# The search for the experts' capacity and the ranks move from the projection into the attention

## The chip, the core and the metric

One core of a Trainium2 chip runs the kernel. The metric is the device time of one launch in microseconds; the kernel before takes 1368.17 us (median of three runs, 1365.37 to 1374.65). Engines are named as in the profile: PE (TensorE) multiplies, DVE (VectorE), ACT (ScalarE) and POOL (GpSimd) do the rest, SP starts transfers. PE writes PSUM, which POOL cannot read.

## The reference

The input is x of 4 x 1024 x 256, so N = 4096 tokens. Layer 0 is what the change touches:

```
xn = layernorm(x)
q, k, v = xn Wq, xn Wk, xn Wv          (16 heads of 16)
s = causal softmax attention(q, k, v) Wout
probs = softmax(xn router_w.T)          (8 experts), top 2 renormalised
each expert keeps its CAP = 640 heaviest tokens of those that chose it
out = sum over kept choices of weight * (silu(d wg) * (d wu)) wd
x = x + s * silu(out)
```

Layer 1 (a linear recurrence beside a gated feed-forward with integer weights) follows and is not changed. Which tokens an expert keeps is settled by two things: the expert's limit, the CAP-th largest weight, and each kept token's rank, which is its place in the expert's queue in memory.

## The kernel before, in words

Four stages run one after the other, each in a block that every engine ends before the next begins: the projection (`build_project`), the attention (`build_attend`), the experts, and layer 1.

**Projection.** Eight chunks of 512 tokens are normalised, turned and multiplied by the router's matrix. One chain of small DVE operations then makes the softmax, the two choices and the `gate` of every token and expert. Then eight passes (`body`, one a chunk) make q, k and v. In a pass PE makes four products of 512 columns (`query_key`, each 6 matmuls because of split numbers) and four tiles of v (`vps`, each 6 matmuls); ACT writes the high part of q and k, DVE the low part (L573), and SP stores both (L272) and v. The rows of v are stored in pieces of 68 numbers, four transfers a chunk (L276).

The limit is found bit by bit, 30 bits in 32 trials, four trials a pass. In a trial DVE sets a bit (L557), compares all gates with it (L559) and sums along tiles (L563); PE sums over partitions with a matrix of ones (L367, `counted`), and DVE keeps or drops the bit (L578, L580, L582). In PE's order the count of trial m stands between `query_key` m and m + 1. After the last pass DVE and PE make the ranks (L591 to L619) and `g.slots`, the row in the queues for each choice.

**Attention.** There are 16 units: four heads of one of four rows of the batch. A unit is 12 steps, listed in `STEPS`. Each unit needs a stack: split q and k of its heads, `qst` and `kst`, in 12 transfers (L778), four buffers of each. For the softmax's maximum, PE makes 48 row tiles a unit, one or two units ahead (L900, `score`, 4 banks), and DVE reduces them (L1023, L1027). The negated maxima are turned (L907), copied by ACT (L970) and written into `qst` by four transfers (L797). In a step PE makes four transposed score tiles (L940, `scoreT`, 3 banks in rotation), ACT takes the exponential (L988), POOL masks the diagonal in 8 of the 12 steps (L865: steps 0 to 3, 7, 9, 10, 11), and PE multiplies v by the result two steps later (L919). The orders of all engines are written out by hand by `slot`, one call a step. At the start SP and ACT fill the stacks' idle rows with transfers of zeros (L770), load four stacks, and load the first expert's weights (L832). POOL sends each token's row to its place in the queues, 64 indirect transfers (L845): 20 at the attention's start, 44 in the last four units.

Of the kernel before, what the change touches and what calls it, by code (L numbers as in the profile page):

```python
# [26 lines left out]
P = 128  # L27
# [14 lines left out]
TOPK = 2  # L42
# [67 lines left out]
def build_project(nc, g, x, Wq, Wk, Wv, router_w):  # L110
# [6 lines left out]
    with ExitStack() as ctx:  # L117
# [37 lines left out]
        hot = two("hot", [P, NT, E])  # L155
# [5 lines left out]
        limit = sb("limit", [P, E], I32)  # L161
        trial = sb("trial", [P, E], I32)
        bit = sb("bit", [P, E], I32)
        grow = sb("grow", [P, E], I32)
        over = sb("over", [P, E, NT], BF16)
        count = sb("count", [P, E], BF16)
        above = sb("above", [P, E, NT])
        ties = sb("ties", [P, E, NT], BF16)
        need = sb("need", [P, E])
        kept = sb("kept", [P, E, NT], BF16)  # L170
        start = sb("start", [P, E, NT])
        resets = sb("resets", [P, E, NT])
        slot = sb("slot", [P, E, NT])
        base = sb("base", [P, E, 1])
        ones = sb("ones", [P, P], BF16)
        before = sb("before", [P, P], BF16)
# [4 lines left out]
        counted = psum("counted", [P, E])  # L181

        ranked, tiles = qk[0][:, 0:E * NT], qk[1][:, 0:E * NT]
# [4 lines left out]
        tally = sem("p_tally")  # L188
# [22 lines left out]
        cut = sem("p_cut")  # L211
# [7 lines left out]
        trial_done = sem("trial_done")  # L219
        trial_step = sem("trial_step")  # L220
        count_done = sem("count_done")
        prefix_in = sem("prefix_in")
        prefix_done = sem("prefix_done")
# [23 lines left out]
        with nc.Block() as block:  # L247
            @block.sync
            def _(sp):
# [17 lines left out]
                for i in range(0, B):  # L267
                    for s in range(2):
# [6 lines left out]
                        for q in range(QUADS):  # L275
                            sp.dma_start(g.v_rows[bass.ds(i * QUADS + q, 1), :, s * TPC:(s + 1) * TPC, :].rearrange(  # L276
                                "o p t c -> p (o t) c"),
                                vrow[s][:, :, 4 * q:4 * q + 4, :].rearrange("p t h c -> p t (h c)")).then_inc(stored[s], 16)
                for s in range(2):
                    sp.wait_ge(stored[s], PRIME + 16 * B * (MC + QUADS))  # L280
# [163 lines left out]
            def _(dve):  # L444
# [70 lines left out]
                def over_tiles(t):  # L515
                    return t[:, :].unsqueeze(2).broadcast_to([P, E, NT])
# [156 lines left out]
def build_attend(nc, g, wg, wu):  # L673
# [3 lines left out]
    with ExitStack() as ctx:  # L677
# [104 lines left out]
        with nc.Block() as block:  # L782
# [55 lines left out]
            def _(pool):  # L838
# [43 lines left out]
                for n in range(EARLY):  # L882
                    send(n)
# [1137 lines left out]
```

## Time and profile before

| | before |
|---|---|
| median of three runs | 1368.17 us |
| profiled execution | 1363.68 us |
| its span | 1361.9 us |
| busy, PE / DVE / ACT / POOL | 1201.5 / 987.7 / 686.5 / 312.8 us |
| routing chain, from 53 us on | ends at 64.6 us |
| first `query_key` to the attention's first transfer | 53.5 to 170.2 us |
| first row tile, first `scoreT` | 194.8, 231.1 us |
| units, one behind the other | 26.87 us each |
| last copy of the attention's output | 668.4 us |

The first five lines are of the whole execution; the rest are places in it, in microseconds from the span's start. Only the stretch up to 670 us is touched by the change. A busy share says little here, since the stages have different limits; the waits inside each stage tell which engine sets its length.

### The profile page before, as it was taken

How to read it: one execution, taken by the hardware profiler on the slowest of the kernel's cores; microseconds unless marked ns; L12 is line 12 of the kernel's file. 1: busy time of each engine (PE TensorE's matmuls, PEld its weight loads, DVE VectorE, ACT ScalarE, POOL GpSimd, SP SyncE). 2: the span in 40 equal slices, each digit the busy share in tenths (PEclk: the TensorE clock that was granted, in tenths of full speed). 3: DMA queues.
4: the chain of work that ended last, by engine and by line, in shares of the span. 5: the costliest groups of instructions: out<-in, count | busy, mean ns of one | idle time of the engine just before them, and what ended most of it. 6: DMA issues, size and time to landing. Idle time of an engine off the chain costs nothing. (4 is left out here: it accounts for less than half of the span.)

```text
span 1361.9 us, 22892 instructions
## 1 busy us (share of the span) xinstructions
PE 1201.5 (88%) x8035; PEld 895.2 (66%) x8035; DVE 987.7 (73%) x2494; ACT 686.5 (50%) x1430; POOL 312.8 (23%) x351
## 2 busy tenths in 40 slices
PE   6787528999999999989698999999988789999997
PEld 6666414333333333334298999999988768888886
DVE  7789828999999999984055565555663578888874
ACT  3333201777887778787554554454534433333332
POOL 0022060111211221487100000000040544444110
PEclk9999855999999999999899999999999889999999
DMA  8079898254464355411236234532440612222100
GB/s 302 12 201 229 188 170 217 42 92 66 81 97 79 66 92 91 90 53 57 78 113 213 84 111 167 178 121 78 163 139 30 192 31 67 70 70 68 37 17 31
DMA packets 101043, 145.85 MB, mean 107 GB/s; under 512 B 29972, under 2 KB 65750, under 8 KB 100704
## 3 DMA queue, kind: packets, MB, share of 16 engines
q1 hardware_dynamic: 93760, 128.90, 36.5%
q0 software_dynamic: 6144, 13.65, 3.9%
q10 hardware_dynamic: 1024, 1.84, 0.9%
q8 instruction: 64, 1.05, 0.3%
q14 instruction: 51, 0.42, 0.1%
HBM read 94.51 MB, written 52.30 MB: 108 GB/s over the span
## 5 line engine op out<-in xcount | busy, mean ns | idle before, releaser
L988 ACT ACTIVATE probs<-scoreT 128x512 f32<-128x512 f32 (+3 forms) x768 | 327.8, 496 | 100.6 <-PE scoreT L940 91.2
L900 PE MATMUL score<-kst,qst 62*128 62x512 f32 (+2 forms) x768 | 259.7, 427 | 32.0 <-DMA vst<-v_rows 30.7
L1023 DVE CUSTOM_DVE_ANT_0 score<-score,queue 128x128 f32<-128x128 f32 (+3 forms) x512 | 241.3, 508 | 44.1 <-PE score L900 42.8
L940 PEld LDWEIGHTS scoreT<-qst,kst 64*128 64x128 f32 x768 | 126.9, 186 | 214.7 <-ACT probs L988 201.0
L940 PE MATMUL scoreT<-qst,kst 64*128 64x512 f32 (+2 forms) x768 | 245.2, 410 | 23.8 <-ACT probs L988 19.3
L1027 DVE TENSOR_REDUCE rowmax<-score 128x1 f32<-128x512 f32 x256 | 172.8, 685 | 14.9 <-PE score L900 13.4
L919 PE MATMUL outps<-probs,vst 128*17 128x512 f32 (+3 forms) x1536 | 162.0, 494 | 5.4 <-POOL probs L865 2.1
L900 PEld LDWEIGHTS score<-kst,qst 62*128 62x128 f32 x768 | 131.5, 195 | 44.9 <-DMA vst<-v_rows 31.2
L865 POOL TENSOR_SCALAR_AFFINE_SELECT probs<-probs 128x512 f32<-128x512 f32 x128 | 81.6, 637 | 323.5 <-ACT probs L988 323.2
L1420 DVE TENSOR_TENSOR hlo<-hidden,hhi 128x320 fp32r<-128x320 f32 x128 | 80.9, 632 | 76.2 <-ACT hhi L1361 76.2
L1361 ACT CAST hhi<-hidden 128x320 fp32r<-128x320 f32 x128 | 58.9, 460 | 133.5 <-DVE hidden L1416 133.5
L1416 DVE TENSOR_TENSOR hidden<-act_out,ups 128x320 f32<-128x320 f32 x128 | 62.2, 486 | 55.9 <-ACT act_out L1357 34.3
L1259 POOL TENSOR_TENSOR state<-state,shares 128x1024 f32<-128x1024 f32 x8 | 19.1, 2393 | 288.8 <-DMA shares<-shares_t 288.8
L105 PE MATMUL yps<-split,fhhi 128*128 128x256 f32 x224 | 65.1, 291 | 16.2 <-DVE fhlo L1824 13.9
L1769 ACT CAST fhhi<-fhidden 128x512 fp32r<-128x512 f32 x48 | 29.8, 621 | 86.7 <-DVE fhidden L1901 86.7
L1023 DVE DVE_READ_ACCUMULATOR2_ANT rowmax<- 128x1 f32 x512 | 71.5, 140 | 0.0
L1626 POOL DMA_INDIRECT answer<-answers,index x64 | 64.5, 1007 | 23.5 <-issue 17.1
L845 POOL DMA_INDIRECT queues<-xn_all,slots x64 | 63.0, 984 | 15.9 <-issue 14.3
L106 PE MATMUL yps<-split,fhlo 128*128 128x256 f32 x224 | 64.4, 288 | 0.0
L107 PE MATMUL yps<-split,fhhi 128*128 128x256 f32 x224 | 64.2, 287 | 0.0
L1357 ACT ACTIVATE act_out<-gps 128x320 f32<-128x320 f32 x128 | 55.4, 433 | 4.9 <-PE gps L107 4.9
L919 PEld LDWEIGHTS outps<-probs,vst 128*17 128x17 f32 x1536 | 26.7, 95 | 47.3 <-issue 28.3
(277 smaller groups left out, 3089.8 us busy)
## 6 DMA issues: line engine op xcount, KB each, us to landing
qk_parts<-parts SPq DMA_DIRECT2D x32, 512.0 KB, 4.0
qst<-qk_parts SPq DMA_DIRECT2D x96, 128.0 KB
kst<-qk_parts SPq DMA_DIRECT2D x90, 128.0 KB
fresh<-in_L_ffn_wg SPq DMA_DIRECT2D x8, 1024.0 KB, 7.0
fresh<-in_L_ffn_wu SPq DMA_DIRECT2D x8, 1024.0 KB, 8.9
raw<-in_L_ffn_wd SPq DMA_DIRECT2D x8, 1024.0 KB, 11.4
queues<-zeros SPq DMA_DIRECT2D x10, 512.0 KB, 7.1
queue<-queues SPq DMA_DIRECT2D x8, 640.0 KB, 4.6
```

Of the source, the lines that this page charges most:

```text
L105: nc.tensor.matmul(out, left[0], right[0], start=first, stop=False)
L106: nc.tensor.matmul(out, left[1], right[0], start=False, stop=False)
L107: return nc.tensor.matmul(out, left[0], right[1], start=False, stop=last)
L865: nc.gpsimd.affine_select(out=tile, in_=tile, compare_op=ALU.is_ge, fill=0.0, base=0, pattern=[[0, 4], [1, P]], channel_multiplier=-1).the ...
L900: nc.tensor.matmul(bank[:, 0:wide], qst[q][part, pair, qt * P:(qt + 1) * P], kst[q][part, pair, k0:k0 + wide], start=True, stop=True).then ...
L919: mm = nc.tensor.matmul(outps[32 * h:32 * h + VW, off:BANK], vst[q][:, j, h * VW:(h + 1) * VW], probs[s % 3][:, h, off:BANK], start=j == 0 ...
L940: nc.tensor.matmul(place(u, m)[:, low:BANK], kst[q][part, pair, j * P:(j + 1) * P], qst[q][part, pair, qc * BANK + low:(qc + 1) * BANK], s ...
L988: nc.scalar.activation(probs[s % 3][:, h, off:BANK], place(u, m)[:, off:BANK], ACT.Exp).then_inc(exp_done, 1)
L1023: nc.vector.tensor_tensor_reduce(out=bank, in0=bank, in1=causal[:, BANK - width:BANK], scale=1.0, scalar=-3e38, op0=ALU.add, op1=ALU.max, ...
L1027: nc.vector.tensor_reduce(top, bank, AX.X, ALU.max).then_inc(max_done, 1)
L1420: nc.vector.tensor_tensor(hlo[:, f, cols], hidden[n % 2][:, :], hhi[:, f, cols].bitcast(F32), ALU.subtract).then_inc(hlo_done, 1)
L1626: nc.gpsimd.indirect_dma_start(answer[k][s][:, t, :], None, g.answers, bass.IndirectOffsetOnAxis(ap=index[s][:, k, t:t + 1], axis=0)).then ...
```

## The change

The projection no longer searches. DVE's routing chain ends with `gate`, written by expert into a tensor that lives on, and the passes only make q, k and v. The rows of v are stored in one transfer a chunk, 1088 numbers a row, and loaded once for a row of the batch.

In the attention POOL searches. A trial is `search(t)`: it adds the counts of the trial before in halves (`fold_counts`, three operations), keeps or drops the bit (two), sets the next (one) and marks the gates with eight comparisons, one an expert. All but the comparisons wait for the one before (`link`). PE counts the marks with four matmuls into a bank of `scoreT` (`count`), in steps 2, 5, 8 and 11 behind the second tile, and ACT copies the result (`copy_tally`). `search` stands on POOL one step after the count. 35 such tallies fill units 0 to 8; the last five are for the ranks, whose running sums two scans on DVE make. The slots come in unit 9, and from there POOL sends one row a step. There are three stacks: their idle rows are written by memsets of DVE (8) and copies of ACT (4), and the stack of unit u + 2 is loaded in step 2 of unit u, where before that of unit u + 3 was. The first expert's weights are loaded in unit 8.

```diff
-        FILLS = 3 + 4 + 2 * E
-        TRIALSTEPS = 5
-        TRIALS = 2 * B * MC
-        assert TRIALS >= BITS
+        FILLS = 3 + E
...
-                        for q in range(QUADS):
-                            sp.dma_start(g.v_rows[bass.ds(i * QUADS + q, 1), :, s * TPC:(s + 1) * TPC, :].rearrange(
-                                "o p t c -> p (o t) c"),
-                                vrow[s][:, :, 4 * q:4 * q + 4, :].rearrange("p t h c -> p t (h c)")).then_inc(stored[s], 16)
+                        sp.dma_start(g.v_rows[bass.ds(n, 1), :, :].rearrange("o p c -> p (o c)"),
+                                     vrow[s][:, :, :, :].rearrange("p t h c -> p (t h c)")).then_inc(stored[s], 16)
...
-                        pe.wait_ge(trial_done, PRIME + n * MC + m + 1)
-                        nc.tensor.matmul(counted[:, :], ones[:, :], count[:, :], start=True, stop=True).then_inc(count_done, 1)
...
-                def count_trial(done):
-
-                    dve.wait_ge(trial_step, PRIME + done)
-                    nc.vector.tensor_tensor(trial[:, :], limit[:, :], bit[:, :], ALU.bitwise_or).then_inc(trial_step, 1)
-                    dve.wait_ge(trial_step, PRIME + done + 1)
-                    nc.vector.tensor_tensor(over[:, :, :], by_expert(gate), over_tiles(trial[:, :].bitcast(F32)),
-                                            ALU.is_ge).then_inc(trial_step, 1)
-                    dve.wait_ge(trial_step, PRIME + done + 2)
-                    with nc.allow_low_precision("counts of at most NT are exact in bfloat16"):
-                        nc.vector.tensor_reduce(count[:, :], over[:, :, :], AX.X, ALU.add).then_inc(trial_done, 1)
...
-                        dve.wait_ge(count_done, PRIME + n * MC + m + 1)
-                        nc.vector.scalar_tensor_tensor(out=grow[:, :], in0=counted[:, :], scalar=float(CAP), in1=bit[:, :],
-                                                       op0=ALU.is_ge, op1=ALU.mult).then_inc(trial_step, 1)
-                        nc.vector.tensor_scalar(bit[:, :], bit[:, :], 1, None, ALU.logical_shift_right).then_inc(trial_step, 1)
-                        dve.wait_ge(trial_step, PRIME + done + 1)
-                        nc.vector.tensor_tensor(limit[:, :], limit[:, :], grow[:, :], ALU.bitwise_or).then_inc(trial_step, 1)
-                        if more or m < MC - 1:
-                            count_trial(done + 3)
...
+TALLY_STEPS = (2, 5, 8, 11)
+TALLY_AT = [4 * s + 1 for s in TALLY_STEPS]
+EXTRAS = sorted(TALLY_AT + [TURN_AT])
+ITEMS = 4 * NS + len(EXTRAS)
+COUNT_ABOVE, RANK_TIES, TOTAL_TIES, RANK_KEPT, TOTAL_KEPT = BITS, BITS + 1, BITS + 2, BITS + 4, BITS + 5
+TALLIES = [t for t in range(TOTAL_KEPT + 1) if t != BITS + 3]
+KEPT_AFTER, SLOTS_AFTER = BITS + 3, BITS + 6
+SCANS = {(8, 4): 0, (9, 1): 1}
+SEND_AT = 9 * NS + 5
...
+STACKS = 3
+RAW_AT = 2 * QUADS
...
-                    if s == LOAD_NEXT and exists(i, unit - 1) and exists(i, unit + 3):
+                    if s == LOAD_NEXT and exists(i, unit - 1) and exists(i, unit + 2):
                         sp.wait_ge(scoreT_done, PRIME + u * 4 * NS)
                         sp.wait_ge(pv_done, PRIME + u * NS)
-                        load(i + (unit + 3) // QUADS, (unit + 3) % QUADS)
+                        load(u + 2)
+                        if u % QUADS == 1 and u + QUADS < B * QUADS:
+                            load_values(u // QUADS + 1)
...
+                def link(ins):
+
+                    steps[0] += 1
+                    ins.then_inc(search_step, 1)
+                    pool.wait_ge(search_step, steps[0])
+
+                def compare(out, bound, op):
+
+                    for e in range(E):
+                        ins = nc.gpsimd.tensor_scalar(out[:, e, :], g.gate[:, e, :], bound[:, e:e + 1].bitcast(F32), None, op)
+                    return ins
+
+                def mark_trial(r):
+                    link(nc.gpsimd.tensor_tensor(trial[:, :], limit[:, :], bits[:, r:r + 1].broadcast_to([P, E]), ALU.add))
+                    compare(over, trial, ALU.is_ge).then_inc(marks_done, 1)
+
+                def fold_counts(t):
+                    pool.wait_ge(tally_in, PRIME + TALLIES.index(t) + 1)
+                    half = PIECE // 2
+                    while half:
+                        link(nc.gpsimd.tensor_tensor(counts[:, :, 0:half], counts[:, :, 0:half], counts[:, :, half:2 * half], ALU.add))
+                        half //= 2
...
+                def search(t):
+                    if t < BITS:
+                        fold_counts(t)
+                        link(nc.gpsimd.tensor_scalar(grow[:, :], counts[:, :, 0], float(CAP), float(1 << (BITS - 1 - t)),
+                                                     ALU.is_ge, ALU.mult))
+                        link(nc.gpsimd.tensor_tensor(limit[:, :], limit[:, :], grow[:, :], ALU.add))
+                    if t < BITS - 1:
+                        mark_trial(t + 1)
+                    if t == BITS - 1:
+                        compare(over, limit, ALU.is_gt).then_inc(marks_done, 1)
+                        compare(ties, limit, ALU.is_equal).then_inc(marks_done, 1)
...
+                    before_this = u * NS + s - 1
+                    if before_this >= 0 and before_this % NS in TALLY_STEPS:
+                        search(before_this // NS * len(TALLY_STEPS) + TALLY_STEPS.index(before_this % NS))
+                    if 0 <= u * NS + s - SEND_AT < NT * TOPK:
+                        send(u * NS + s - SEND_AT)
...
+                        if u < STACKS:
+                            pe.wait_ge(idle_set, PRIME + IDLE_PARTS)
...
+                def count(t, item):
+                    free_place(pe, item - NTURNED)
+                    out = tally_place(t)
+                    if t <= COUNT_ABOVE:
+                        pe.wait_ge(marks_done, PRIME + t + 1)
+                        for n in range(NT // PIECE):
+                            mm = nc.tensor.matmul(out.rearrange("p (e t) -> p e t", e=E), full[:, :],
+                                                  over[:, :, n * PIECE:(n + 1) * PIECE], start=n == 0, stop=n == NT // PIECE - 1)
+                        mm.then_inc(tally_done, 1)
...
+                        if exists(i, unit) and tally_here(u, m) is not None:
+                            count(tally_here(u, m), extra_of(u, m))
...
+                def copy_tally(t):
+                    act.wait_ge(tally_done, PRIME + TALLIES.index(t) + 1)
+                    out = counts if t <= COUNT_ABOVE else ranked if t in (RANK_TIES, RANK_KEPT) else totals
+                    nc.scalar.copy(out[:, :, :].rearrange("p e t -> p (e t)"), tally_place(t)).then_inc(tally_in, 1)
...
+                for n in range(2):
+                    for stack in (qst[n], kst[n]):
+                        for part in idle_parts(stack):
+                            nc.vector.memset(part.bitcast(F32), 0.0).then_inc(idle_set, 1)
```

In PE's order, step 5 of unit 0 (its last three tiles; `outps` is the product with v of step 3). Before:

```order
L940 MATMUL scoreT<-qst,kst 128x512
L900 MATMUL score<-kst,qst 128x384
L940 MATMUL scoreT<-qst,kst 128x512
L900 MATMUL score<-kst,qst 128x512
L940 MATMUL scoreT<-qst,kst 128x512
L900 MATMUL score<-kst,qst 128x256
L919 MATMUL outps<-probs,vst 17x128 x4
```

With the change:

```order
L984 MATMUL scoreT<-qst,kst 128x512
L928 MATMUL score<-kst,qst 128x384
L984 MATMUL scoreT<-qst,kst 128x512
L928 MATMUL score<-kst,qst 128x512
L944 MATMUL scoreT<-over,full 128x64 x4
L984 MATMUL scoreT<-qst,kst 128x512
L928 MATMUL score<-kst,qst 128x256
L963 MATMUL outps<-probs,vst 17x128 x4
```

The four matmuls of a count stand behind the second tile, so that everything behind them on PE waits for POOL's marks.

In POOL's order, from the mask of step 0 of unit 0 to the masks of steps 7 and 9; the first search stands behind the mask of step 3, the second between that and the mask of step 7. Before, nothing but masks (L865) stood there. With the change:

```order
L876 AFFINE_SELECT probs<-probs 128x4x128 x4
L821 TENSOR_TENSOR counts<-counts 128x8x4
L821 TENSOR_TENSOR counts<-counts 128x8x2
L821 TENSOR_TENSOR counts<-counts 128x8
L834 TENSOR_SCALAR grow<-counts 128x8
L836 TENSOR_TENSOR limit<-limit,grow 128x8
L814 TENSOR_TENSOR trial<-limit,bits 128x8
L810 TENSOR_SCALAR over<-gate_by_expert,trial 128x32 x8
```

These seven rows behind the masks are one trial; the same seven follow for the next. Of the four searches of a unit those of steps 3, 9 and 0 stand directly behind a mask, that of step 6 behind none.

## Rows read from the trace of the kernel before

**Rows 1.** PE timeline of the projection: start us, us, engine line op, tiles, count [idle before <-releaser]

```profile
65.91 0.19 PE L367 MATMUL counted<-count,ones 128*128 128x8 bf16 x1 [9.50 <-DVE count L563]
...
79.00 0.48 PE L105 MATMUL qk<-split 128*128 128x512 f32 x1
...
80.47 0.28 PE L105 MATMUL vps<-split 128*128 128x256 f32 x1
...
81.91 0.18 PE L367 MATMUL counted<-count,ones 128*128 128x8 bf16 x1
...
93.62 0.18 PE L367 MATMUL counted<-count,ones 128*128 128x8 bf16 x1
...
97.70 0.18 PE L367 MATMUL counted<-count,ones 128*128 128x8 bf16 x1 [1.71 <-DVE count L563]
```

**Rows 2.** timelines of VectorE and of GpSimd: a slow small operation of a trial, and its neighbour

```profile
94.03 1.27 DVE L582 TENSOR_TENSOR limit<-limit,grow 128x8 int32<-128x8 int32 x1
...
94.00 2.52 POOL L305 TENSOR_TENSOR split<-turned_all,split 128x512 fp32r<-128x512 f32 x2 [9.18 <-ACT split L424]
```

**Rows 3.** windows: stretch, length, busy us (x instructions) of each engine, PEclk, DMA share, GB/s

```profile
69.00:77.00 8.00, 7.40 (x41) 6.52 (x40) 5.81 (x15) 2.96 (x5) 2.53 (x2) 1.00 0.34 130
77.00:89.00 12.00, 9.53 (x55) 7.80 (x54) 11.21 (x30) 4.61 (x7) 2.53 (x2) 1.00 0.93 223
180.00:190.00 10.00, 0.00 (x0) 0.00 (x0) 0.00 (x0) 0.00 (x0) 7.55 (x9) 0.50 1.05 152
```

**Rows 4.** DMA view: issues, KB each, median us from issue to landing

```profile
v_rows<-vrow SPq DMA_DIRECT2D x32, 136.0 KB, 5.1
```

**Rows 5.** SP queue's timeline: the attention's first transfer; one stack load; one load of maxima

```profile
170.19 0.77 SPq L770 DMA_DIRECT2D qst<-answers  x2
...
262.98 1.60 SPq L778 DMA_DIRECT2D qst<-qk_parts  x2
...
280.63 2.41 SPq L797 DMA_DIRECT2D qst<-maxturned  x4
```

**Rows 6.** PE timeline of the attention's start

```profile
194.79 1.12 PE L900 MATMUL score<-kst,qst 62*128 62x512 f32 x4 [30.70 <-DMA vst<-v_rows]
...
221.92 6.06 PE L900 MATMUL score<-kst,qst 62*128 62x256 f32 x12 [0.53 <-DVE rowmax L1023]
231.09 0.77 PE L940 MATMUL scoreT<-qst,kst 64*128 64x512 f32 x1 [3.10 <-DMA qst<-maxturned]
```

**Rows 7.** windows: one unit of the attention

```profile
343.50:370.40 26.90, 25.03 (x195) 10.32 (x197) 25.11 (x85) 21.45 (x52) 5.08 (x8) 1.00 0.51 82
```

**Rows 8.** POOL timeline: masks of steps 3 and 9, and of step 0 of the next unit

```profile
348.56 0.64 POOL L865 TENSOR_SCALAR_AFFINE_SELECT probs<-probs 128x512 f32<-128x512 f32 x1 [0.99 <-ACT probs L988]
...
362.89 0.64 POOL L865 TENSOR_SCALAR_AFFINE_SELECT probs<-probs 128x512 f32<-128x512 f32 x1 [4.25 <-ACT probs L988]
...
369.72 0.63 POOL L865 TENSOR_SCALAR_AFFINE_SELECT probs<-probs 128x512 f32<-128x512 f32 x1 [1.97 <-ACT probs L988]
```

**Rows 9.** PE timeline: where the third tile of steps 5 and 11 waits for ScalarE

```profile
350.83 0.50 PE L940 MATMUL scoreT<-qst,kst 64*128 64x512 f32 x1 [0.16 <-ACT probs L988]
...
365.38 0.38 PE L940 MATMUL scoreT<-qst,kst 64*128 64x256 f32 x1 [0.28 <-ACT probs L988]
```

**Rows 10.** ACT timeline: the last exponential of step 1

```profile
370.69 0.38 ACT L988 ACTIVATE probs<-scoreT 128x256 f32<-128x256 f32 x1 [0.28 <-PE scoreT L940]
```

**Rows 11.** POOL groups by shape: xcount | busy us, mean ns | idle before

```profile
L305 POOL TENSOR_TENSOR split<-turned_all,split 128x512 fp32r<-128x512 f32 x16 | 20.2, 1283 | 115.4 <-ACT split L424 115.4
L1259 POOL TENSOR_TENSOR state<-state,shares 128x1024 f32<-128x1024 f32 x8 | 19.1, 2393 | 288.8 <-DMA shares<-shares_t 288.8
```

**Rows 12.** line 1621 of GpSimd: duration ns min/median/max

```profile
L1621 POOL COPY index<-slots x8: 183/652/677, 1056.5 to 1248.0; 128x8 uint32<-128x8 uint32 x8
```

**Rows 13.** POOL timeline: an operation that waits for GpSimd's own one before

```profile
1.24 0.29 POOL L94 TENSOR_SCALAR_AFFINE_SELECT ident<-ident 128x128 f32<-128x128 f32 x1 [0.24 <-POOL ident L92]
```

**Rows 14.** line 1061 of VectorE, the only memset it has

```profile
L1061 DVE MEMSET outps<- x1: 485/485/485, 170.7 to 170.7; 128x512 f32 x1
```

More of the change, by code:

```diff
@@ L160, in build_project @@
         total = sb("total", [P, NT])
[L161 to L176, printed above, removed]
         qk = [psum(f"qk{m}", [P, CHUNK]) for m in range(2)]
@@ L380, in _ @@
                 pe.wait_ge(wlo_done, PRIME + 3)
-                pe.wait_ge(filled, PRIME + FILLS)
-                pe.wait_ge(cut, PRIME + 2)
                 rows(pe, body)
-                pe.wait_ge(trial_done, PRIME + TRIALS + 1)
-                nc.tensor.matmul(counted[:, :], ones[:, :], count[:, :], start=True, stop=True).then_inc(count_done, 1)
-                pe.wait_ge(lo_done, PRIME + 2 * B * MC)
-                for n, marks in enumerate((ties, kept)):
-                    pe.wait_ge(prefix_in, PRIME + n + 1)
-                    flat = marks[:, :, :].rearrange("p e t -> p (e t)")
-                    nc.tensor.matmul(ranked, before[:, :], flat, start=True, stop=True)
-                    nc.tensor.matmul(tiles, ones[:, :], flat, start=True, stop=True).then_inc(prefix_done, 1)
             @block.scalar
@@ L697, in build_attend @@
         outT = [sb(f"outT{n}", [P, BANK], F32) for n in range(2)]
+        limit = sb("limit", [P, E], I32)
+        trial = sb("trial", [P, E], I32)
+        grow = sb("grow", [P, E], I32)
+        bits = sb("bits", [P, BITS], I32)
+        over = sb("over", [P, E, NT], BF16)
+        ties = sb("ties", [P, E, NT], BF16)
+        kept = sb("kept", [P, E, NT], BF16)
+        counts = sb("counts", [P, E, PIECE], F32)
+        need = sb("need", [P, E], F32)
+        ranked = sb("ranked", [P, E, NT], F32)
+        totals = sb("totals", [P, E, NT], F32)
+        start = sb("start", [P, E, NT], F32)
+        resets = sb("resets", [P, E, NT], F32)
+        pick = sb("slot_pick", [P, NT, E], F32)
+        base = sb("base", [P, E], F32)
+        full = sb("full", [P, P], BF16)
+        before = sb("before", [P, P], BF16)
         score = [psum(f"score{n}", [P, BANK]) for n in range(NSCORE)]
@@ L852, in slot @@
                     qc, j = STEPS[s]
[L853 to L858 removed]
+                    last = i == B - 1
                     if s in MASKED_STEPS and exists(i, unit):
@@ L1553, in build_finish @@
         out_step = sem("out_step")
-        out_stored = [sem(f"out_stored{s}") for s in range(2)]
+        out_stored = g.out_stored
+        primed.extend(out_stored)
         LN = 7
```

299 lines of the change are left out of this document (160 added, 139 removed).

## The prediction

> **What bounds the kernel now.** I read four stretches, in the order of the program, each by the wait that ends last in it.
>
> The passes of the projection. PE's timeline shows the rhythm: the count at 81.91 and the same count one chunk later at 93.62, so a chunk takes 11.71 us [rows 1]. PE's own work is less. The six matmuls of one `query_key` take from 79.00 to 80.47, 1.47 us, and the twelve of two v tiles from 80.47 to 81.91, 1.44 us [rows 1]. A chunk has 24 of each: 5.88 + 2.88 = 8.76 us. The missing 3 us are waits such as that of 97.70, 1.71 us for DVE's count [rows 1]. DVE is busy 11.21 of 12 us there, PE 9.53 [rows 3]. So the trials bound the passes, not the products. The DMA engines stand at 0.93 [rows 3], which would be the next limit.
>
> The end of the search and the attention's entrance. PE ends its last product near 157, and the next stage's first transfer starts at 170.19 [rows 5]: the time between is DVE's ranks. From there the first row tile takes until 194.79, for the transfers of the first stack, and the first `scoreT` until 231.09, the last 3.10 us of it for a transfer of maxima behind the other loads [rows 6].
>
> A unit of the attention. In 26.9 us PE is busy 25.03, DVE 25.11, ACT 21.45, POOL 5.08 [rows 7]. PE and DVE are both nearly full, and PE stops briefly for ACT's exponentials [rows 9]. Only POOL has room, but whatever PE has to wait for there costs its full length.
>
> **The change, part by part.**
>
> (a) *The passes.* Up to now the first count waited until 65.91 [rows 1]. The routing chain stays, so the first low part is ready near 64.8. By then PE has also made the second product and two v tiles; two products and two v tiles of the first chunk remain, 2 x 1.47 + 1.44 = 4.4 us, up to twice that at half clock; I take 5.5. Then seven chunks of 8.76 = 61.3, the last copy of v (1.0) and its store, 5.1 us from issue to landing [rows 4]. End at 64.8 + 5.5 + 61.3 + 6.1 = 137.7, against 170.2 [rows 5]: **-32.5 us**. Bounds: if nothing disturbs it, 2 us more; if a chunk costs 11.2 us for DMA (below), 17 us less.
>
> The DMA engines allow it, I think: with only q and k stored they moved 130 GB/s at a share of 0.34, or 380 GB/s at full share; with v's short pieces in, 223 at 0.93, or 240 [rows 3]. A chunk stores 2.65 MB; in 8.76 us that is 303 GB/s, with 4352-byte rows of v in place of 272-byte pieces. The Trainium skill, DMA: Bandwidth & Descriptors, section Why small descriptors are slow, puts the loss of a 256-byte descriptor at 27%. By that rule the old pieces would not have cost enough for 240 GB/s, and the long rows would win less than I assume; no sum here hangs on it unless DMA becomes the bound.
>
> (b) *The entrance.* The first stack is 1.57 MB. At the entrance's 152 GB/s [rows 3], and slower in the first microseconds, it lands some 12.5 us after the first issue, as idle rows, sends and early weights are gone. PE now also waits for the idle rows. DVE has eight memsets of 14 x 2048; its one memset of 512 took 0.485 [rows 14]; four times as long is 1.9, eight are 15.5; at double rate in SBUF about 9. ACT's four copies end near 11.5. I take 14 us to the first tile, bounds 12.5 and 17. From the first tile to the end of the second unit's tiles it was 221.92 + 6.06 - 194.79 = 33.2 us [rows 6], by DVE's pace, which stays; with half the bytes ahead of it the transfer of maxima no longer holds PE. So 47.5 us instead of 231.09 - 170.19 = 60.9: **-13.4 us**, bounds -15 and -10.
>
> (c) *The counts themselves.* 35 tallies, of one matmul (the four prefix ones) or four. One count of 8 columns shows 0.18 us [rows 1]; four behind one another cost between that and 0.72. I take 0.3, near the lower end as they overlap: **+10.5 us**. ACT's 35 copies fit beside its 21.45 of 26.9.
>
> (d) *PE waits for marks.* This term decides. The search behind step s+1 must be done before the count of step s+3. Behind the mask of step 3 there is time from 348.56 + 0.64 = 349.20 to 350.83, 1.63 us, when PE would get on; behind that of step 9 from 363.53 to 365.38, 1.85 us [rows 8, 9]; behind that of step 0 from 370.35 until the exponential ends, 370.69 + 0.38, and reaches PE at 371.15: 0.8 us [rows 8, 10]. The fourth search, in step 6, has no mask ahead and over 5 us: no wait.
>
> How long a search takes no row shows. A POOL operation with two inputs took 1.283 us for 512 numbers and 2.393 for 1024 [rows 11]: 2.17 ns each and 0.17 fixed. The three folds (32, 16, 8 numbers) are then 0.24, 0.21 and 0.19, the three others of 8 numbers 0.19 each: 1.21. Each waits for its predecessor; the one such gap with a row is 0.24 [rows 13], the floor near 0.05; I take 0.12, six times 0.72. Eight comparisons of 32 numbers, not linked, 0.14 each: 1.1. With the first start **3.1 us**. From below: gaps of 0.05 and comparisons overlapping, 1.9. From above: a POOL copy of 8 numbers took 0.183 at best but 0.652 at the median [rows 12]; near that, over 6. I stay by the fixed part of the large operations, which agrees with the 0.183.
>
> At 3.1 the waits are 1.5, 1.25 and 2.3 us; of each some 0.3 falls in with PE's stop for ACT [rows 9]. Trials give 8, 7 and 7 of them: 8 x 1.2 + 7 x 0.95 + 7 x 2.0 = **+30 us**. PE's in-order queue holds row tiles and `scoreT` behind the count, and with them DVE and ACT.
>
> *Does POOL disturb DVE?* A DVE operation of 8 numbers ran 1.27 us beside a POOL subtraction [rows 2], and usually 0.16. In the attention the masks run beside DVE's reductions from PSUM without a trace of it (0.63 to 0.64 [rows 8]). I count nothing; the three small operations on maxima a unit could lose 1 us each. The same page, section Key points, names DVE operations with two SBUF inputs as those that collide; that fits both.
>
> (e) *The rest.* The stack of unit u+2 is issued at 262.98, and slot 9 of that unit comes at 280.63 [rows 5], so its first tile is due about 14 us after issue; 1.57 MB at 135 to 165 GB/s need 10.5 to 12 us. It fits by some 2 us, less when sends run beside it in units 10 to 13: +1.5. POOL's block of ranks and slots before the mask of step 7 in unit 9: +1.5. v's long loads ahead of the maxima: +1. Together **+4**, bounds 0 and +15. The sends, spread out, free POOL in the last units, where nobody waited for it.
>
> **Sum**: -32.5 - 13.4 + 10.5 + 30 + 4 = -1.4 us on 1363.68, so 1362. That execution lies 4.5 us under the median of 1368.17; I forecast between the two bases, **1364 us**. What a measurement of this kernel can tell from no change is about 1%, 13.7 us.
>
> **The rivals.**
> 1. *POOL is quick* (search of 1.9 us): waits of 0.3, 0 and 1.1 us, in all 8 us. Sum -32.5 - 13.4 + 10.5 + 8 + 4 = -23, about 1342. It decides below 2.4 us. For it: memset-like overlap of POOL operations; against: six links. Chance 0.36, with the cases where my 0.3 for a count is too high.
> 2. *POOL's small operations are slow* (search of 4.3 us): waits of 2.7, 2.45 and 3.5 us, less 0.3, 19 + 15 + 22 = 57 us. Sum +26, about 1392, slower. It decides above 3.7 us. For it: the median of 0.652 [rows 12]; against: nothing in units 0 to 8 runs on POOL but masks. Chance 0.2.
> 3. *Three stacks are too few*: a load over 14 us stops PE at the first tile of step 8. At 2 us in 13 units +26, about 1390. Chance 0.05.
> 4. *The passes stay at DMA's limit*: 11.2 us a chunk, +17, about 1381: the search's move frees little. Chance 0.04.
>
> My forecast has 0.35, with 1354 to 1378 as its own range. Range for all: **1336 to 1396**. Faster by over 1%: 0.36; within: 0.37; slower: 0.27.
>
> **What would show it.** The counts gone from the projection and a chunk at 8.8 us; the attention's first transfer at 138; the first `scoreT` 47 us behind it; in units 1 to 7 PE waiting before the counts of steps 2, 5 and 11 for POOL's comparisons and not before that of step 8, units of 26.87 + 1.2 + 4 = 32 us; units 10 to 13 back at 27; POOL's search 3.1 us from first fold to last comparison. I am wrong if the units stay under 29 us (rival 1), if they go over 35 (rival 2), if PE waits at step 8's first tile for a transfer (rival 3), or if SP's stores trail the passes (rival 4).

## The result, and the profile after

The changed kernel takes 1461.22 us (median of 4 runs, 1454.78 to 1468.04) against 1367.76 us of the kernel before, run beside it: a ratio of 1.068 (95% interval 1.062 to 1.074), slower. The forecast was 1364 us with a range of 1336 to 1396; the time is 65 us above its upper end.

The profiled execution has a span of 1464.0 us, against 1361.9 before. Reading the start of each unit from ScalarE's copy of the maxima, in both timelines, gives a balance that closes. Up to the first such copy 40.1 us are won (220.4 to 180.3). Units 0 to 7, with the trials, take 336.6 us instead of 221.2: 115.4 lost. Units 8 to 14 take 206.9 instead of 191.7: 15.2 lost. The last unit takes 50.3 instead of 35.2: 15.1 lost. Behind it 3.5 are won. Together that is the 102.1 us between the two spans.

The won part first. These are rows of the SP queue (issues), of VectorE and of TensorE of the changed kernel: start us, us, engine line op, tiles, count [idle before <-releaser].

```profile
124.01 0.46 SPq L246 DMA_DIRECT2D v_rows<-vrow  x1
132.38 0.47 SPq L246 DMA_DIRECT2D v_rows<-vrow  x1
136.59 2.68 SPq L721 DMA_DIRECT2D qst<-qk_parts  x6
```

```profile
137.06 1.76 DVE L1127 MEMSET qst<- 14x2048 f32 x1 [5.11 <-PEq L218]
139.31 1.76 DVE L1127 MEMSET qst<- 14x2048 f32 x1 [0.48 <-issue]
...
152.77 1.76 DVE L1127 MEMSET kst<- 14x2048 f32 x1 [0.48 <-issue]
```

```profile
154.64 1.12 PE L928 MATMUL score<-kst,qst 62*128 62x512 f32 x4 [23.34 <-DVE kst L1127]
...
187.68 1.05 PE L984 MATMUL scoreT<-qst,kst 64*128 64x512 f32 x2
```

A chunk is 8.37 us now (124.01 to 132.38), and the attention's first transfer starts at 136.59 instead of 170.19 [rows 5]. The first row tile follows 18.05 us later, behind the last of VectorE's eight memsets, and the first `scoreT` 51.1 us after the first transfer, where it was 60.9 [rows 5, 6].

The lost part. First TensorE's waits of the whole kernel (for what, us in total, times, longest), then one trial on GpSimd, then the four counts of a unit on TensorE.

```profile
PE scoreT L944 <- POOL over L810: 68.2, 22, 3.8
PE scoreT L984 <- ACT probs L1041: 31.1, 77, 1.4
PE score L928 <- DVE kst L1127: 23.3, 1, 23.3
```

```profile
260.39 0.64 POOL L876 TENSOR_SCALAR_AFFINE_SELECT probs<-probs 128x512 f32<-128x512 f32 x1 [4.72 <-ACT probs L1041]
260.99 0.84 POOL L821 TENSOR_TENSOR counts<-counts 128x32 f32<-128x32 f32 x3
261.93 0.27 POOL L834 TENSOR_SCALAR grow<-counts 128x8 int32<-128x8 f32 x1
262.27 0.20 POOL L836 TENSOR_TENSOR limit<-limit,grow 128x8 int32<-128x8 int32 x1
262.56 0.20 POOL L814 TENSOR_TENSOR trial<-limit,bits 128x8 int32<-128x8 int32 x1
262.85 2.69 POOL L810 TENSOR_SCALAR over<-gate_by_expert,trial 128x32 bf16<-128x32 f32 x8
```

```profile
255.01 0.29 PE L944 MATMUL scoreT<-over,full 128*128 128x64 bf16 x4
265.69 0.37 PE L944 MATMUL scoreT<-over,full 128*128 128x64 bf16 x4 [2.99 <-POOL over L810]
277.94 0.37 PE L944 MATMUL scoreT<-over,full 128*128 128x64 bf16 x4 [3.79 <-POOL over L810]
289.00 0.37 PE L944 MATMUL scoreT<-over,full 128*128 128x64 bf16 x4 [3.09 <-POOL over L810]
```

The search runs from 260.99 to 265.54, 4.55 us. The six linked operations take 1.86 of it and the eight comparisons 2.69, or 0.337 each. The counts are those of steps 8, 11, 2 and 5: the first waits for nothing, the three others 2.99, 3.79 and 3.09 us. That is the pattern of term (d), with longer waits. (In three units the wait at the count of step 5 is only 1.57 to 1.80.)

What the prediction did not have at all stands in the columns of the windows: stretch, length, busy us (x instructions) of PE, PEld, DVE, ACT and POOL, PEclk, DMA share, GB/s. First a whole unit, then the 18 us around its first stop, then the last unit.

```profile
258.50:302.00 43.50, 32.37 (x211) 13.40 (x211) 25.64 (x84) 22.60 (x56) 21.05 (x64) 0.76 0.28 44
```

```profile
257.00:263.00 6.00, 5.28 (x39) 2.24 (x39) 5.25 (x18) 4.38 (x12) 2.10 (x8) 1.00 0.03 6
263.00:265.00 2.00, 0.00 (x0) 0.00 (x0) 0.95 (x4) 0.26 (x2) 2.00 (x7) 0.94 0.00 0
265.00:269.00 4.00, 3.31 (x22) 2.02 (x22) 1.04 (x4) 0.96 (x4) 1.69 (x4) 0.50 0.00 0
269.00:271.00 2.00, 2.00 (x11) 0.15 (x8) 1.55 (x5) 1.38 (x3) 0.08 (x1) 0.50 0.00 0
271.00:275.00 4.00, 2.81 (x26) 1.50 (x22) 2.99 (x9) 2.75 (x8) 1.95 (x7) 0.93 0.09 33
```

```profile
723.70:774.00 50.30, 47.25 (x216) 17.37 (x216) 0.00 (x0) 25.98 (x62) 7.00 (x11) 0.63 0.07 21
```

TensorE stands still from 263 to 265, and the granted clock falls from 1.00 to 0.50 (from 2.4 to 1.2 GHz) and stays there for six microseconds in which TensorE works again. So this stop of 3 us is paid about twice: once in idle time, and once more because some 5 us of busy time behind it run at half the clock. Over the unit the clock is 0.76, where it was 1.00 [rows 7], and PE is busy for 32.4 us instead of 25.0 with 16 matmuls more. The last unit has no stop for marks and yet runs at 0.63.

### The profile page after: what moved, and what is told of

The parts are those of the page before. It is cut to its first block and busy times, and to the rows that moved or that the text cites. A ratio compares the mean times of both kernels' runs of the same rounds, so it can differ in the third digit from the quotient of the medians.

```text
span 1464.0 us, 23246 instructions
## 1 busy us (share of the span) xinstructions
PE 1262.6 (86%) x8126; PEld 922.2 (63%) x8126; DVE 935.7 (64%) x2289; ACT 708.0 (48%) x1469; POOL 458.4 (31%) x853
## 5 line engine op out<-in xcount | busy, mean ns | idle before, releaser
L1041 ACT ACTIVATE probs<-scoreT 128x512 f32<-128x512 f32 (+3 forms) x768 | 334.7, 494 | 176.6 <-PE scoreT L984 169.1
L928 PE MATMUL score<-kst,qst 62*128 62x512 f32 (+2 forms) x768 | 282.7, 464 | 24.7 <-DVE kst L1127 23.3
L984 PE MATMUL scoreT<-qst,kst 64*128 64x512 f32 (+2 forms) x768 | 269.1, 458 | 31.9 <-ACT probs L1041 31.1
L984 PEld LDWEIGHTS scoreT<-qst,kst 64*128 64x128 f32 x768 | 143.4, 215 | 239.9 <-ACT probs L1041 207.2
L963 PE MATMUL outps<-probs,vst 128*17 128x512 f32 (+3 forms) x1536 | 193.0, 580 | 3.1 <-POOL probs L876 1.5
L928 PEld LDWEIGHTS score<-kst,qst 62*128 62x128 f32 x768 | 146.8, 218 | 38.6 <-issue 23.7
L1483 DVE TENSOR_TENSOR hidden<-act_out,ups 128x320 f32<-128x320 f32 x128 | 62.1, 485 | 56.1 <-ACT act_out L1424 34.9
L810 POOL TENSOR_SCALAR over<-gate_by_expert,trial 128x32 bf16<-128x32 f32 x240 | 80.8, 366 | 3.0
L944 PE MATMUL scoreT<-over,full 128*128 128x64 bf16 x124 | 10.3, 215 | 68.6 <-POOL over L810 68.2
L795 POOL DMA_INDIRECT queues<-xn_all,slots x64 | 63.4, 990 | 14.3 <-issue 13.4
```

The source lines that it names most:

```text
L810: ins = nc.gpsimd.tensor_scalar(out[:, e, :], g.gate[:, e, :], bound[:, e:e + 1].bitcast(F32), None, op)
L928: nc.tensor.matmul(bank[:, 0:wide], qst[u % STACKS][part, pair, qt * P:(qt + 1) * P], kst[u % STACKS][part, pair, k0:k0 + wide], start=Tru ...
L963: mm = nc.tensor.matmul(outps[32 * h:32 * h + VW, off:BANK], vst[u // QUADS % 2][:, j, 4 * q + h, :], probs[s % 3][:, h, off:BANK], start= ...
L984: nc.tensor.matmul(place(u, m)[:, low:BANK], kst[u % STACKS][part, pair, j * P:(j + 1) * P], qst[u % STACKS][part, pair, qc * BANK + low:( ...
L1041: nc.scalar.activation(probs[s % 3][:, h, off:BANK], place(u, m)[:, off:BANK], ACT.Exp).then_inc(exp_done, 1)
```

## The experiments

My theory: (1) the search is too long, because the eight comparisons take 0.337 us each; (2) the stops pull the granted clock down, which costs some 30 to 45 us more; (3) units 8 to 14 lose because the rotation of the score banks keeps four places for tallies in every unit, also where there is none. Rivals: the waits alone cost and the clock is a bystander; the masks, the transfers or the sends hold the units.

### The search ahead of the mask

```
 def slot(i, k):                      # GpSimd
+    if before_this ... in TALLY_STEPS: search(...)
     if s in MASKED_STEPS ...: affine_select(...)
-    if before_this ... in TALLY_STEPS: search(...)
```

> The one edit: in GpSimd's slot the search stands ahead of the causal mask instead of behind it, so that it no longer waits for the exps of its step. In the changed kernel the search takes 4.54 us and TensorE waits 22 times for its marks, 68.2 us in all (2.99, 3.79, 3.09 in a unit; none at the count of step 8). Theory: the time lost is the search's length against its window, and on top of it the granted clock, which falls to its lower level because of these stops. The windows grow to about 3.3 us, so that two waits of about 1.2 us a unit are left (some 18 us in all, 50 less), and the clock comes back in units 0 to 7 (mean from 0.78 to 0.9 or more), which gives another 35 to 45: about 1370 us (1355 to 1390), units of 30 to 32 us. Rival A, the waits alone cost time and the clock is a bystander: about 1410 us, units of 35. Rival B, the masks now wait for the search and the value matmuls for the masks: the waits only change their name, 1440 us or more.

1395.2 us, ratio 1.013 (1.004 to 1.023). Thirteen waits for marks are left, 17.0 us in all. Units 1 to 7 take 30.3 to 32.7 us at a clock of 0.89 to 1.00:

```profile
246.58:279.08 32.50, 28.43 (x211) 11.81 (x211) 25.44 (x84) 22.57 (x57) 20.92 (x65) 0.89 0.35 59
```

51 us of waits went and 66 us of time, although a new cost came in: the long block of slots now stands ahead of a mask in unit 9 (38.5 us; last experiments). Units 0 to 7 alone became 84.0 us shorter (336.6 to 252.6), 33 more than the waits. The time lies above the theory's range (1355 to 1390) and under rival A's 1410; unit 9 accounts for that, and the clock came back. Rival B falls but for that unit.

### The waits filled with work

```
 def count(t, item):                  # TensorE
     if t <= COUNT_ABOVE:
+        if t and t % 4 != 2:
+            for _ in range(28):
+                matmul(scoreT[item % NTURNED][:, 0:P], full, before)
         pe.wait_ge(marks_done, PRIME + t + 1)
```

> Work is added and nothing removed: ahead of each wait for marks (the counts of steps 2, 5 and 11 of a unit) TensorE runs 28 matmuls of full by before, 128x128 in bf16, into the bank that the count overwrites right after. They take about 1.5 us at the upper clock and 3 us at the lower, inside waits of 3.0 to 3.8 us; GpSimd's search is untouched. Theory (stops pull the granted clock down, and the lower clock costs about 45 us in units 0 to 7): the mean granted clock of units 0 to 7 rises from 0.78 to 0.9 or more, and the kernel gets faster though it does more: about 1420 us (1405 to 1440). Rival A (only the waits cost): no gain, 1461 to 1475, since the fillers are hidden at best.

1430.1 us, ratio 1.044 (1.037 to 1.052): 31 us less than the changed kernel, with some 600 matmuls more. One filled stop on TensorE, and the window of one unit:

```profile
266.12 1.74 PE L944 MATMUL scoreT<-before,full 128*128 128x128 bf16 x28
269.80 0.29 PE L947 MATMUL scoreT<-over,full 128*128 128x64 bf16 x4 [1.94 <-POOL over L810]
```

```profile
290.07:327.05 36.98, 30.86 (x295) 15.53 (x295) 25.54 (x84) 22.58 (x57) 20.96 (x64) 1.00 0.32 52
```

The granted clock is 0.96 to 1.00 in units 1 to 7, which take 37 to 38.5 us instead of 42 to 43.8; GpSimd's busy time is the same. Units 0 to 7 fall from 336.6 to 297.1 us. This run carries the second part of the theory: the stops are nearly as long (22 times 28 matmuls in 1.74 us, then a wait of 0.9 to 1.9, 28.3 us in all; together 66.6 against 68.2), only TensorE does something in them. My number of 1420 was 10 too low; the last unit (0.62 again, 50.8 us) is untouched.

### The marks in two operations

```
-for e in range(E): tensor_scalar(out[:, e, :], g.gate[:, e, :], bound[:, e:e+1], None, op)
+link(tensor_tensor(start, g.gate, bound broadcast over tokens, ALU.subtract))
+tensor_scalar(out[:, :, :], start[:, :, :], 0.0, None, op)
```

> The one edit: the marks of a trial come from two operations over all experts (gate minus bound, 256 elements to a partition, then one comparison with zero) instead of eight comparisons of 32 elements with a bound per partition (0.337 us each, 2.69 us together). By the 0.70 us of a subtraction of 256 elements in the ranks and some 0.8 for the comparison, the marks take 1.5 to 1.6 us and the search 3.5 instead of 4.54. Theory (search length against window, and the clock on top): the 22 waits fall from 68.2 to about 45 us, and more than these 23 us is won, since shorter stops leave more of the upper clock: about 1425 us (1405 to 1440). Rival, waits alone: 1438 us, with the clock of units 0 to 7 still at 0.78. If the eight small comparisons were not what is long, the search stays at 4.5 and the time at 1461.

1430.5 us, ratio 1.046 (1.040 to 1.052). All units 1 to 7 take 37.5 us, at 0.82:

```profile
253.17:290.68 37.51, 30.51 (x211) 12.55 (x211) 25.67 (x84) 22.57 (x56) 16.11 (x40) 0.82 0.33 51
```

The two operations, by GpSimd's groups (xcount | busy us, mean ns | idle before) of the next kernel, which has the same marks:

```profile
L811 POOL TENSOR_SCALAR over<-start 128x256 bf16<-128x256 f32 x31 | 26.4, 853 | 2.7
L809 POOL TENSOR_TENSOR start<-gate_by_expert,trial 128x256 f32<-128x256 f32 x30 | 18.5, 617 | 2.4
```

1.47 us and a link instead of 2.69: a search 1.1 us shorter, 22 times, is 24 us. The waits fell by 29 (68.2 to 39.1), the time by 31, and units 0 to 7 by 40.2 (336.6 to 296.3), so here too they won more than the waits. The small comparisons look mostly like a fixed price: eight times as many numbers cost 2.5 times as much, though the long comparison is with a constant and the short ones are with a bound per partition, which this run does not separate.

### Both edits

> Both edits together: search ahead of the mask (alone 1395 us, with 13 waits of 1.3 us left) and marks from two operations (search about 3.5 us). Windows of 3.25 and 3.4 us are left against it: the last waits are under 0.3 us each, the clock stays up in units 1 to 7, which take 28.5 to 30 us instead of 31 to 33: about 1372 us (1360 to 1385). Rival: something else than the marks holds these units (the masks behind the search), then 1395 again.

1370.9 us (10 runs), ratio 1.004 (1.000 to 1.008): the loss is gone.

```profile
241.25:270.04 28.79, 25.75 (x211) 10.86 (x211) 25.39 (x84) 22.37 (x57) 16.19 (x41) 1.00 0.44 67
```

This window measures term (c): a unit with four counts and no stop, at full clock, takes 28.8 us against 26.9 [rows 7]. Four counts cost 1.9 us, 0.48 each. TensorE is busy for only 0.7 us of that (25.75 against 25.03), 0.18 a count; in the rest it stands, as its short waits for ScalarE and for marks grew from 1.7 to 2.8 us. A count also takes a place in the rotation of three banks; that this is what makes it dear fits, but is not tested apart.

### The rotation without holes

```
 def item_of(u, m):                   # the place of a score in the rotation
-    return u * ITEMS + m + sum(m > at for at in EXTRAS)
+    return at_item["score", u, m]    # from a list with the existing tallies only
```

> The one edit: the rotation of the three score banks counts only the tallies that exist, instead of leaving a place for four in every unit. Units 8 to 14 have no trials, and yet take 28.8 to 30.4 us against 26.9 to 27 before the change. Theory: the empty places make TensorE wait for an exp one place earlier than it need (0.5 to 0.7 us at several places of a unit), so units 9 to 14 fall by 1.5 to 2 us each, and the time to about 1449 us (1444 to 1455). Rival: those units are slow for another reason (rows sent to the queues, the load of the third stack), then they stay at 29 to 30 us and the time within 0.3% of 1461.

1451.5 us, ratio 1.059 (1.051 to 1.068). One of the units without tallies:

```profile
603.22:630.09 26.87, 24.98 (x195) 10.25 (x195) 24.95 (x85) 21.42 (x52) 16.91 (x21) 1.00 0.50 108
```

Its counterpart in the changed kernel took 29.99 us, at a mean clock of 0.94; the one behind it, at 1.00 in both kernels, took 29.91 and now 27.51. Units 8 to 14 fall by 10.6 us, the last by 6.5. The time agrees with the expected 1449, in profile and runs, though the runs' intervals touch; what decides is the window. GpSimd's sends run in this unit (16.91 us busy) and do not disturb it. Of the last unit's 6.5 us it is not shown that they belong to the rotation: its clock is 0.73 here and 0.63 in the changed kernel, and it differs between kernels that have the same attention (next run).

### V in short pieces again

```
-sp.dma_start(v_rows[chunk], vrow[s] as one row of 4352 bytes a partition and chunk)
+for q in range(QUADS): sp.dma_start(v_rows[chunk] columns of q, vrow[s] heads 4q to 4q+3)  # 272-byte pieces
```

> V's rows go to memory as before the change again: four transfers a chunk with 272-byte pieces, instead of one with long pieces; the search stays in the attention. It tests term (a) of the prediction, that a chunk is bound by what the DMA engines take for short pieces and not by TensorE: chunk period back from 8.38 to about 11 us, and the first transfer of the attention from 136.6 to about 165 us: about 1490 us (1480 to 1500). Rival: a chunk is now bound by TensorE alone, which the removal of the trials made shorter: the chunks stay near 8.4 us, and so does the time, 1461.

1469.4 us, ratio 1.074 (1.067 to 1.081); the profiled spans, 1464.9 and 1464.0, are nearly the same, with a last unit of 47.59 us at a clock of 0.70 where the changed kernel had 50.33 at 0.63. The chunk stays at 8.38 us. The same 50 us of the projection, of the changed kernel and then of this one:

```profile
80.00:130.00 50.00, 50.00 (x289) 44.02 (x288) 16.60 (x24) 25.15 (x35) 12.69 (x10) 1.00 0.85 319
```

```profile
80.00:130.00 50.00, 50.00 (x288) 44.00 (x288) 16.31 (x25) 25.15 (x35) 12.85 (x11) 1.00 1.10 317
```

PE is busy for all of it in both. The rival was right, and my expectation wrong: TensorE bounds a chunk, and the long rows save only about 4 us at the attention's first transfer (140.84 against 136.59). In the second window 317 GB/s at a share of 1.10 are 288 at full share, against 375 in the first: 23% less. But only 3.3 of the 15.9 MB of that window are 272-byte pieces (24 transfers of 136 KB); the rest are q and k, as before. If the rest went at 375, an estimate for the pieces alone is some 155 GB/s at full share, about 59% less. The Trainium skill, DMA: Bandwidth & Descriptors, section Why small descriptors are slow, gives 27% for a 256-byte descriptor; by this estimate the short pieces cost more here. Neither the 23% nor the prediction's 37% out of [rows 3] is a price of the pieces, since both are read from mixed traffic.

### The edits together

> The former kernel with the rotation of the score banks counting existing tallies only (alone it took 30 to 27 us off each of units 9 to 14 and 1461 to 1451.5). If the two causes are apart they add: units 8 to 14 at 27 to 28 us, the last unit 44 or less, 12 to 20 us less than the former kernel, about 1355 us (1340 to 1370), faster than the kernel before by 1%. Rival: with four tallies in a unit the holes were none, and the gain ends with what the lone edit showed, 10 us.

1351.1 us, ratio 0.990 (0.987 to 0.993), faster than the kernel before. The two causes are apart and add: units 10 to 14 together fall by some 11.5 us, 9.1 in the lone edit. Nearly all of the rest of the 20 us is the last unit (51.06 to 41.35 us, at a clock of 0.61 and 0.79). But unit 9 takes 36.3 us, and TensorE's timeline has the reason:

```profile
468.49 0.63 PE L972 MATMUL outps<-probs,vst 128*17 128x128 f32 x8 [7.24 <-POOL probs L888]
```

> The former kernel with the idle rows of the three stacks zeroed by three engines: stack 0 by VectorE (4 instead of 8 memsets, 1.76 us and a gap of 0.48 each), stack 1 by GpSimd, stack 2 by ScalarE as now. The first tile of the attention starts 18 us after the first transfer and waits for VectorE's last memset. Theory: it comes 8 to 9 us earlier, unless GpSimd's four take over 2.5 us each: about 1347 us, 8 less than the former kernel (5 to 10). Rival: the first stack's transfers are the next to be late, then 3 us or less.

1348.8 us, ratio 0.987 (0.982 to 0.993). VectorE is done with its four memsets 147.58 us in, but the first tile is at 153.13, 14.5 us after the first transfer, and now waits for a transfer of `kst` instead of for a memset. The rival was right in kind: the first tile comes 3.5 us earlier, counted from the first transfer (14.5 against 18.1). The first copy of the maxima comes 2.0 us earlier (178.79 against 180.76), as the projection ended 1.6 us later in this execution. That the time itself fell is not shown: of the profiled span's 4.6 us less, the last unit alone has 6.4, at another clock (34.91 against 41.35).

> The kernel with the search ahead of the mask, two-operation marks and no holes (1351 us), with one edit: the step that works out the ranks' slots (step 36 of the search: 20 small operations, 10.3 us in a row from 457.4 to 467.6) stands behind the mask of its slot again. In that kernel TensorE waits 7.24 us for the mask behind it, and unit 9 takes 36.3 us at a mean clock of 0.86 against 26.9 for its neighbours. Theory: the wait shrinks to 1.5 us or less (the kernel as changed had 1.49 there), unit 9 falls to 28 to 30 us, and the time by 7 to 8 us to about 1343 (1338 to 1348). Rival: the ten microseconds only push the next mask instead, and the time stays at 1351.

1349.4 us, ratio 0.984 (0.979 to 0.989). Unit 9 falls to 27.2 us as expected, unit 10 rises from 26.9 to 30.7, and the last unit from 41.35 to 43.90:

```profile
444.62:471.83 27.21, 25.39 (x196) 10.60 (x196) 25.11 (x85) 21.74 (x54) 14.50 (x29) 1.00 0.72 189
471.83:502.52 30.69, 26.38 (x195) 10.81 (x195) 24.93 (x84) 21.41 (x52) 21.11 (x25) 0.94 0.45 105
612.02:655.92 43.90, 42.93 (x216) 16.19 (x216) 0.00 (x0) 25.48 (x63) 7.01 (x12) 0.73 0.08 24
```

TensorE now waits in unit 10, for a mask that stands on GpSimd behind the end of the same block and the first two sends:

```profile
474.51 1.17 PE L975 MATMUL outps<-probs,vst 128*17 128x384 f32 x8 [2.40 <-POOL probs L889]
```

Of the 9.1 us won in unit 9, unit 10 takes 3.8 back (a stop of 2.40, and the clock behind it) and the last unit 2.5; the profiled spans differ by 2.3. So my theory was half right and the rival half: the wait got shorter, 2.4 instead of 7.24, but it moved on and was not under 1.5. The two sends take 2.3 of the 3.5 us between the block's end and that mask, so here the sends have a part in a wait.

> The same edit on the kernel that also spreads the idle rows of the stacks over three engines (1348.8 us). Expected: about 1341 us (1334 to 1346), some 2% below the kernel before; the last unit between 34.9 and 41.4 us, by the clock that it gets. Rival as before: 1349.

1346.6 us (6 runs), ratio 0.982 (0.978 to 0.986). It is faster than the kernel before and than the changed one; against the two before it the difference is within what the runs can tell. The expected 1341 was not reached: its last unit ran at a clock of 0.73 (43.82 us).

### The clock of the last unit

The last unit, of the kernel with idle rows spread and then of the one with the slots behind the mask (last row above): the same 216 matmuls, 34.91 us at 1.00 or 43.90 at 0.73.

```profile
617.67:652.58 34.91, 33.49 (x216) 13.71 (x216) 0.00 (x0) 25.28 (x62) 7.03 (x12) 1.00 0.10 30
```

```
-elif exists(i, unit) and n in FILLED and off >= BANK // 2:
+elif exists(i, unit) and (n in FILLED or off < BANK // 2):
```

> The last unit has no row tiles of a unit behind it, and its mean granted clock came out at 1.00 in one kernel (34.9 us; the kernel before 35.2) and at 0.73 in others (43.9 us), with the same matmuls in the same places up to the fall. The edit, on the kernel of 1346.6 us: the fillers of that unit (two 128x128 matmuls of the identity a step in the masked half) also run in its other steps, four a step. Theory, that TensorE's fuller work holds its clock as it did in the filled waits: the unit takes 35 to 38 us at 1.00 and the time falls to about 1340 (1335 to 1344). Rival: here the clock falls though TensorE is busy all the time, so work does not hold it, the unit stays at 44 us or over, and the time at 1347 to 1350.

Median 1379.8 us of four runs that lie far apart (1362.9, 1364.1, 1395.4, 1399.5), so without an interval. In the profiled one, which is the fastest, the clock is held, and the work costs more than it gives (the unit took 43.82 us without it):

```profile
614.28:667.44 53.16, 53.10 (x288) 26.41 (x288) 0.00 (x0) 28.35 (x62) 6.97 (x11) 1.00 0.07 19
```

Whether it was the work that held it, this does not show, since the unit had 1.00 once without it, and two of the runs had a mean clock of 0.92 instead of 0.95. What decides the level in the last unit stays open.

## Why the prediction was wrong

**(a) The passes: held.** 137.7 forecast for the attention's first transfer, 136.59 measured; a chunk of 8.37 us against 8.76, with TensorE busy for all of it. Two small errors cancel in part: seven chunks were 2.7 us shorter, the other terms together 1.6 longer. The side argument on the DMA engines was wrong by its numbers and right in its outcome: even the short pieces would have fitted.

**(b) The entrance: right in kind, 3.6 us too good.** -9.8 instead of -13.4. The term that missed is VectorE's eight memsets: 1.76 us each, as the upper of my two values said (1.9), and 0.48 between them, so 17.4 us and a first tile at 18.05 instead of 14, beyond the bound of 17. The transfers alone would have given 14.5.

**(c) The counts: mis-sized.** I took 0.3 us for a count and 10.5 in all. It is 0.48 in a unit without stops, some 15 for the trials, and most of it is not the matmuls' own time (0.18) but time in which TensorE stands.

**(d) The waits for marks: right in mechanism, wrong in one term, and the sum incomplete.** The three windows, the 22 waits and the free count of step 8 all came. The six linked operations were forecast at 1.21 + 0.72 = 1.93 us and took 1.86. The step that failed first is "Eight comparisons of 32 numbers, not linked, 0.14 each". No row stood behind the 0.14: it is less than the fixed part of 0.17 in the prediction's own fit, which was made on operations with two tensor inputs and gives 0.24 for 32 numbers (an addition of 32 took 0.254). A comparison with a bound per partition takes 0.337. With a search of 4.5 my own windows give 2.9, 2.65 and 3.7 us, and the trace has 3.09, 2.99 and 3.79. The waits came to 68.2 us where 30 stood. With 68.2 in the sum it gives about 1400, so this step alone does not explain 1461. So rival 2 held in its condition (a search over 3.7 us; units over 35), but its 1392 was 69 us short as well, for the reason below. The Trainium skill, GPSIMD Engine Reference, section Performance pitfalls for Q7 kernels, has about 102 cycles for each small read, from which the prediction estimated 0.17 us by two reads; the trace has twice that.

**What no case had: the clock.** 115.4 us were lost in units 0 to 7. The waits are 68.2, the counts 15, which leaves 32; the kernel with filled waits gave back 39 us there by holding the clock, so 32 to 39 us are its share, as an estimate. This is the second step that failed: "whatever PE has to wait for there costs its full length" puts at nothing what follows a stop, as if TensorE went on at the same speed afterwards. The trace of before had a hint: in the stretch where PE was idle at the attention's entrance the granted clock was 0.50 [rows 3], and I did not ask what a stop of 3 us does.

**(e) The rest: +4 was too small, and for another reason.** The third stack's loads never held PE (rival 3 fell). The places for absent tallies cost 10.6 us in units 8 to 14 (shown by the kernel without holes), a cost that the prediction did not have. The last unit lost 15.1. It took 47.6 to 51.1 us in the kernels with holes and 34.9 to 43.9 in those without (53.2 with added work), at clocks between 0.61 and 1.00; how much of this is the holes and how much the clock, and why the clock falls there, is open.

The final version shows what the idea was worth: with a search of 3.4 us ahead of the mask, the won 40 us are larger than what the counts take, and the kernel is 1.8% faster than before (1.4 to 2.2%).

## What to carry to other kernels

Before moving a loop's work to an engine with room, work out its longest chain against the window in which the result is due, with a price from an operation of the same form and size, and merge many small operations into few. Put the work with a deadline ahead of work that has none, in the in-order queue. Cost a stop of TensorE of some 3 us at more than its length, and look at the granted clock behind it: here such stops were followed by microseconds at half speed. A rotation of buffers that keeps places for rare items costs in every round in which they are absent.

## What the runs showed of the hardware

- A stop of TensorE of about 3 us was followed by some six microseconds at 0.50 in the windows above, and by 3 to 10 behind other stops of the same trace; the same stop filled for 1.74 us of its length with unneeded matmuls mostly left the clock at 1.00 (0.96 to 1.00 over a unit), and doing more work made the kernel 31 us faster.
- The clock can also fall while TensorE is busy. In the last unit of the kernel without holes it fell with PE busy for 13.5 of the 14 us around the fall (first three rows), at the same place of the program where the kernel before kept 1.00 (last row):

```profile
724.00:730.00 6.00, 5.95 (x39) 2.53 (x39) 0.00 (x0) 4.30 (x12) 1.33 (x3) 1.00 0.10 23
730.00:732.00 2.00, 2.00 (x13) 0.86 (x12) 0.00 (x0) 2.00 (x5) 0.00 (x0) 1.00 0.03 8
732.00:738.00 6.00, 5.53 (x22) 1.30 (x21) 0.00 (x0) 4.00 (x9) 0.00 (x0) 0.54 0.22 44
```

```profile
653.00:659.00 6.00, 5.30 (x33) 1.46 (x32) 0.00 (x0) 5.08 (x12) 0.63 (x1) 1.00 0.35 94
```

- GpSimd: a comparison of 32 numbers a partition with a bound per partition 0.337 us in a row of eight, of 256 numbers with a constant 0.853; a subtraction of 256 0.617; additions of 8 to 32 numbers 0.21 to 0.25.
- VectorE: a memset of 14x2048 float32 1.76 us and 0.48 to the next one; GpSimd's takes 1.80.
